# Second layer's loop: another walk of the weighted products on GpSimd, and the projection's halving and bias on ScalarE and GpSimd

## The chip, the cores and the metric

The kernel runs on one core of one Trainium2 chip. The metric is the device time of one execution in microseconds (us); the times given are medians of several runs. In the profile the engines are PE (TensorE matmul) and PEld (its weight loads), DVE (VectorE), ACT (ScalarE), POOL (GpSimd) and SP (SyncE).

## The reference

Two layers work on x of 32 sequences x 256 tokens x 128 features, 8192 tokens in all. Only the second layer is touched by the change. For each token it computes, with 16 heads of 8 elements each:

```python
qkv = einsum('bnm,fm->bnf', xn, Wqkv).reshape(b, n, 16, 24)
q, k, v = qkv[..., :8], qkv[..., 8:16], qkv[..., 16:]
scores = einsum('bnhd,bngd->bnhg', q, k) / 8     # head against head of the same token
attn = softmax(scores, axis=-1)
out = einsum('bnhg,bngd->bnhd', attn, v)
s = out.reshape(b, n, 128) @ Wproj.T + bproj
g = silu(sum_e cw[:, e] * expert_e(xn))          # 8 experts of three matmuls, top 2 gates
x = x + s * g
```

The kernel writes silu(y) as y * (1 + tanh(y / 2)) / 2. The half is taken in s: what is multiplied with the gate is s / 2 = projection * 0.5 + bproj * 0.5. The halved bias lies ready in `hbp`.

## The kernel before

The second layer is a loop over 16 blocks `i` of 512 tokens, each four tiles `t` of 128 tokens (tokens on the partitions). Each engine runs its own program, `layer1(i, p)`, once a block; a block's work is spread over neighbouring passes, and counting semaphores (`b_...`) order the engines. Instructions of one engine run in the order in which they are written. Blocks 2 to 13 are in a loop instruction on DVE, PE and POOL, the others are unrolled.

In each block, for each tile: PE computes q, k and v into a PSUM bank (`qkv1`). ACT copies k and v to SBUF (`copy_kv`, L673, two instructions: v transposed to element-major, L682, or head-major for the fourth tile, L680; k at L683). DVE multiplies q with each head's k (`product`, L1015, 2048 elements a partition), sums over the eight elements (`scores`, L1019), takes the maximum of each head (L1023) and subtracts it (L1028). ACT takes the exponential (`exps`, L671; L667 for the fourth tile). POOL multiplies the weights with v (`weigh_v`, L472).

For the first three tiles, `weigh_v` (L485) writes into `av`, laid out head, element, key, so that DVE can sum over the neighbouring keys (`sum_av`, L1050). For the fourth tile (L480) it writes `av3`, laid out key, head, element; there PE sums the 16 keys by 16 accumulating matmuls with the identity (`sum_heads`, L1326), and DVE divides by the sum (`heads_out3`, L1042). `heads_out` (L1059) does so for the first three tiles.

Then PE transposes the heads (L1168), ACT copies them (L691), and PE projects them into bank 0 (`project`, helper `token_major`, L1173). DVE's `half_sp` (L1066) reads the bank, halves it, adds `hbp` and writes `sp1`, a pass after its block's attention. POOL multiplies `sp1` with the gated expert sum `gy` (L505) and adds x (L508), both in `add_x`; SP stores the block.

Beside this the experts run: PE's `hidden1` (L1279) and `out1` (L1173), ACT's `relu_hidden` (L640) and `weigh_expert` (L647, which waits for POOL to have added the expert before last), POOL's `add_expert` (L493). ACT's `copy_wT` (L709) gives PE the transposed gates that the experts' biases need.

Of the kernel before, what the change touches and what calls it, by code (L numbers as in the profile page):

```python
# [8 lines left out]
P = 128  # L9
# [61 lines left out]
def two_layers(nc, x, w4, wo, w1b, w2, wqkv, wproj, gate, l1, l2, l3, cols, rows, b2, b3, consts, out):  # L71
# [19 lines left out]
    with ctx:  # L91
# [9 lines left out]
        def signal(name, per=1, start=0):  # L101
            return Signal(sem(name), per, start)
# [48 lines left out]
        def part(n):  # L151
            used[0] += n
            assert used[0] <= WORK
            return work[:, used[0] - n:used[0]]

        def lay(ap, pat, **kw):
            return ap.rearrange(pat, **kw)
# [38 lines left out]
        used[0] = 0  # L196
        xT = [part(NT) for _ in range(2)]
        cwb = [lay(part(TB * E), "p (j e) -> p j e", j=TB) for _ in range(2)]
        ks, vs1 = (lay(part(TB * P), "p (j c) -> p j c", j=TB) for _ in range(2))
        gates_at = used[0]  # L200
        prod = part(H * H * HD)
        av = [lay(part(H * HG * H), "p (h c g) -> p h c g", h=H, c=HG) for _ in range(2)]
# [109 lines left out]
        b_tt = signal("b_tt")  # L312
        b_th = signal("b_th")
        b_gy = signal("b_gy", 1, 1)
        b_sb = signal("b_sb", 1, 1)
        b_fin = signal("b_fin", 1, 1)
        b_out = signal("b_out")

# [109 lines left out]
        def _(pool):  # L428
            pool.sem_inc(b_ya.sem, 2)
            pool.sem_inc(b_fin.sem, 1)  # L430
            pool.sem_inc(b_gy.sem, 1)
            pool.sem_inc(b_sb.sem, 1)
            pool.sem_inc(out_done, 16)
            nc.gpsimd.memset(fill, 0.0)
            nc.gpsimd.iota(tid[:, :], pattern=[[P, NTILE]], base=0, channel_multiplier=1).then_inc(tid_ready, 1)
# [36 lines left out]
            def weigh_v(i, p, t, first):  # L472

                pool.wait_ge(b_a.sem, b_a.at(i, t + 1))
                if t == NSUM:
                    if not first:
                        pool.wait_ge(b_avp.sem, b_avp.at(i, 0))
                    a_b = A3.rearrange("p (h g) -> p g h", h=H).unsqueeze(3).to_broadcast([P, H, H, HD])
                    v_b = vs1[:, t, :].rearrange("p (g d) -> p g d", g=H).unsqueeze(2).to_broadcast([P, H, H, HD])
                    nc.gpsimd.tensor_tensor(av3.rearrange("p (g h d) -> p g h d", g=H, h=H), a_b, v_b, ALU.mult).then_inc(b_av.sem, 1)  # L480
                else:
                    a = av_of(p, t)
                    a_b = a[:, :, HD, :].unsqueeze(2).to_broadcast([P, H, HD, H])
                    v_b = vs1[:, t, :].rearrange("p (d g) -> p d g", g=H).unsqueeze(1).to_broadcast([P, H, HD, H])
                    nc.gpsimd.tensor_tensor(a[:, :, 0:HD, :], a_b, v_b, ALU.mult).then_inc(b_av.sem, 1)  # L485

            def add_expert(i, p, e):
                if e == 0:
# [11 lines left out]

            def add_x(i):

                pool.wait_ge(b_gy.sem, b_gy.at(i, 1))
                pool.wait_ge(b_sb.sem, b_sb.at(i, 1))
                nc.gpsimd.tensor_tensor(fin, sp1, gy, ALU.mult).then_inc(b_fin.sem, 1)  # L505
                pool.wait_ge(b_fin.sem, b_fin.at(i, 1))
                pool.wait_ge(out_done, i * 16 + 16)
                nc.gpsimd.tensor_tensor(obuf[:, :, :], byt(fin), x_all[:, tiles(i), :], ALU.add).then_inc(b_out.sem, 1)  # L508
# [28 lines left out]
        def _(act):  # L537
# [91 lines left out]
            def normalise1(i):  # L629
# [4 lines left out]
                    r = av_(xn1[i % 2][:, j, :], x_all[:, t, :], ACT.Identity, scale=rstd_all[:, t:t + 1], bias=nmr_all[:, t:t + 1])  # L634
                r.then_inc(b_xn.sem, 1)

            def relu_hidden(i, n, e, edge=False):
                k = hid(n, e, edge)
                act.wait_ge(b_h.sem, b_h.at(i, k))
                av_((h1s, h2s)[n - 1][e % 2][:, :], banks[4 + k % 2][:, :], ACT.Relu,  # L640
                    bias=col((C_LB1, C_LB2)[n - 1] + e)).then_inc(b_hs.sem, 1)
# [31 lines left out]
            def copy_kv(i, t, first):  # L673
                act.wait_ge(b_qkvp.sem, b_qkvp.at(i, t + 1))
                if not first:
                    act.wait_ge(b_av.sem, b_av.at(i, t + 1 - TB))
                qkv = banks[1 + t % 2][:, 0:3 * P].rearrange("p (h c) -> p h c", h=H)
                v_h = qkv[:, :, 2 * HD:3 * HD]
                if t == NSUM:
                    av_(vs1[:, t, :].rearrange("p (h d) -> p h d", h=H), v_h, ACT.Copy)  # L680
                else:
                    av_(vs1[:, t, :].rearrange("p (d h) -> p d h", h=H), v_h.rearrange("p h d -> p d h"), ACT.Copy)  # L682
                av_(ks[:, t, :].rearrange("p (h d) -> p h d", h=H), qkv[:, :, HD:2 * HD], ACT.Copy).then_inc(b_kv.sem, 1)  # L683

            def copy_xT(i):
                act.wait_ge(b_xT.sem, b_xT.at(i, 1))
# [25 lines left out]
                act.wait_ge(b_lgs, 1)  # L712
                av_(gw[1], gw[0], ACT.Exp).then_inc(b_ex, 1)

            def layer1(i, p, first=False, last=False):
                copy_kv(i, 1, first)
                expert_step(i, p, 0, first)
                hidden_step(i, 1)
                copy_wT(i)
                weigh_expert(i, p, 0)  # L720
                exps(i, p, 0, first)
                start_y(i, p, first)
                copy_kv(i, 2, first)
                expert_step(i, p, 2)
                if not first:
                    tanh1(i - 1, 1 - p)
                exps(i, p, 1, first)
                expert_step(i, p, 3)
                copy_kv(i, 3, first)
                expert_step(i, p, 4)  # L730
                exps(i, p, 2, first)
                expert_step(i, p, 5)
                if not first:
                    copy_oT(i - 1)
                if not last:
                    copy_kv(i + 1, 0, False)
                expert_step(i, p, 6)
                exps(i, p, 3, first)
                expert_step(i, p, 7, last=last)
# [9 lines left out]
            exp_gate()  # L749
            copy_kv(0, 0, True)  # L750
            relu_hidden(0, 1, 0, edge=True)
            layer1(0, 0, first=True)
            with act.Fori(0, (NB - 2) // 2) as r:
                layer1(r * 2 + 1, 1)
                layer1(r * 2 + 2, 0)
            layer1(NB - 1, 1, last=True)
            weigh_expert(NB - 1, 1, E - 1)
            tanh1(NB - 1, 1)
            copy_oT(NB - 1)

        @block.vector
        def _(dve):
# [247 lines left out]
            def product(i, t):  # L1010

                dve.wait_ge(b_kv.sem, b_kv.at(i, t + 1))
                q_b = banks[1 + t % 2][:, 0:3 * P].rearrange("p (h c) -> p h c", h=H)[:, :, 0:HD].unsqueeze(2).to_broadcast([P, H, H, HD])
                k_b = ks[:, t, :].rearrange("p (g d) -> p g d", g=H).unsqueeze(1).to_broadcast([P, H, H, HD])
                v.tensor_tensor(prod.rearrange("p (h g d) -> p h g d", h=H, g=H), q_b, k_b, ALU.mult).then_inc(b_qk.sem, 1)  # L1015

            def scores(i, t):
# [41 lines left out]
                v.tensor_tensor(o1[:, 0:NSUM * P].rearrange("p (j h d) -> p j h d", h=H, d=HD), red[:, :, :, 0:HD],  # L1059
                                rden.unsqueeze(3).to_broadcast([P, NSUM, H, HD]), ALU.mult).then_inc(b_of.sem, 1)  # L1060

            def half_sp(i):

                dve.wait_ge(b_s.sem, b_s.at(i, 1))
                dve.wait_ge(b_fin.sem, b_fin.at(i, 0))
                v.scalar_tensor_tensor(byt(sp1), byt(banks[0][:, :]), 0.5, hbp.unsqueeze(1).to_broadcast([P, TB, P]),  # L1066
                                       ALU.mult, ALU.add).then_inc(b_sb.sem, 1)

            def route():

                lg, ex, first_, second, low, eq = gw
# [30 lines left out]
            def layer1(i, p, before=2):  # L1102

                if before:
                    sum_av(i - 1, 1 - p, 2)
                product(i, 0)
                if before > 1:
                    half_sp(i - 2)
                if before:
                    denominators3(i - 1)  # L1110
                scores(i, 0)
                if before:
                    inverses(i - 1)
                maxima(i, 0)
                less_maxima(i, 0)

                product(i, 1)
                if before:
                    inverses3(i - 1)
                scores(i, 1)  # L1120
                if before > 1:
                    dve.wait_ge(b_oTp.sem, b_oTp.at(i - 2, 1))
                if before:
                    heads_out(i - 1)
                maxima(i, 1)
                less_maxima(i, 1)

                if before:
                    heads_out3(i - 1)
                sum_av(i, p, 0, not before)  # L1130
                product(i, 2)
                scores(i, 2)
                maxima(i, 2)
                less_maxima(i, 2)

                sum_av(i, p, 1, not before)
                product(i, 3)
                scores(i, 3)
                maxima(i, 3)
                less_maxima(i, 3)  # L1140
# [9 lines left out]
            layer1(NB - 2, 0)  # L1150
            layer1(NB - 1, 1)
            sum_av(NB - 1, 1, 2)
            half_sp(NB - 2)
            denominators3(NB - 1)
            inverses(NB - 1)
            inverses3(NB - 1)
            heads_out(NB - 1)
            heads_out3(NB - 1)
            half_sp(NB - 1)

        @block.tensor
        def _(pe):
# [157 lines left out]
            def sum_heads(i, before):  # L1320

                pe.wait_ge(b_av.sem, b_av.at(i, TB))
                if before > 1:
                    pe.wait_ge(b_sb.sem, b_sb.at(i - 1, 1))
                for g in range(H):
                    last = mm(banks[0][:, 0:P], ident[:, :], av3[:, g * P:(g + 1) * P], start=(g == 0), stop=(g == H - 1))  # L1326
                last.then_inc(b_avp.sem, 1)
# [110 lines left out]
```

## Time and profile before

| what | value |
|---|---|
| median of 3 runs | 1094.05 us (1091.5 to 1094.54) |
| the profiled execution's own time | 1092.51 us |
| its span, from the first to the last instruction | 1090.7 us |
| mean granted TensorE clock | 0.94 |

The profile is of one execution. Its span leaves out 1.8 us of the execution's own time. Starts are counted in us from the span's start; the second layer's loop takes about the second half of the span. A line such as "L485" is a line of the kernel before. In an answer in order of time, the number in square brackets is the idle time of the engine ahead of the instruction, and who ended it.

### The profile page before, as it was taken

To read this page: it belongs to the slowest core of one execution; us is meant where nothing else is said; L and a number is where in the kernel's file an instruction comes from. 1 tells how busy PE (TensorE), PEld (TensorE's weight loads), DVE (VectorE), ACT (ScalarE), POOL (GpSimd) and SP (SyncE) were. 2 spreads that over 40 slices of the span, in tenths; PEclk is the share of its full clock that TensorE was granted. 3 is DMA by queue.
4 is the path that set the end of the run, shared out by engine and by line. 5 is a ranking of instruction groups with operands and counts; after the bars stand their busy time and mean duration, and the time that the engine had idled before them with its cause. 6 is when DMAs were issued, how large, how long until landed. Compare 5 with 4: busy or idle time off the path is not lost.

```text
span 1090.7 us, 20556 instructions
## 1 busy us (share of the span) xinstructions
PE 974.8 (89%) x5772; PEld 739.6 (68%) x5773; DVE 859.6 (79%) x1403; ACT 633.9 (58%) x1709; POOL 655.4 (60%) x399
## 2 busy tenths in 40 slices
PE   0769999799999999972979999999999999999993
PEld 0345555499999999972955666666566666666663
DVE  6747777566666666649579999999999999999992
ACT  1335666343443434433837778777777877777771
POOL 0165555112222222220009999999999999999996
PEclk9879999899999999995569999999999999999996
DMA  9960000001111111116000000000000000000000
GB/s 260 219 189 27 27 27 27 15 24 38 36 36 34 34 33 32 34 40 151 1 1 11 11 21 10 11 20 20 20 20 20 20 0 20 20 20 20 10 11 20
DMA packets 61249, 43.29 MB, mean 40 GB/s; under 512 B 7176, under 2 KB 54674, under 8 KB 61216
## 3 DMA queue, kind: packets, MB, share of 16 engines
q1 hardware_dynamic: 56864, 34.45, 12.8%
q0 software_dynamic: 4352, 8.43, 2.4%
q8 instruction: 17, 0.28, 0.1%
q14 instruction: 16, 0.13, 0.0%
HBM read 21.03 MB, written 17.90 MB: 36 GB/s over the span
## 4 chain that ended last, share of the span: by engine, by line
PE 58%; DVE 24%; issue 6%; POOL 4%; SPq 3%; DMA 3%; ACT 2%; DVEq 0%; POOLq 0%; ACTq 0%
PE bank L1239 12%; PE bank L1250 12%; PE bank L1173 8%; PE bank L1279 8%; DVE work L1019 6%; DVE work L1015 6%; PE bank L1326 5%; PE bank L1193 4%; PE bank L1194 4%; DVE work L1050 4%; DMA xs<-work 2%; PE bank L1168 2%; SPq L367 2%; DVE bank L1023 1%; DVE st_all L774 1%
## 5 line engine op out<-in xcount | busy, mean ns | idle before, releaser
L485 POOL TENSOR_TENSOR work<-work 128x2048 f32<-128x2048 f32 x48 | 218.1, 4543 | 86.6 <-ACT work L671 86.6
L1279 PE MATMUL bank<-work,l_sb 128*128 128x512 f32 x512 | 248.2, 607 | 13.4 <-ACT work L640 12.8
L469 POOL DMA_INDIRECT gs<-work x72 | 70.2, 975 | 201.5 <-DVE work L940 181.8
L1173 PEld LDWEIGHTS bank<-l_sb,wts 128*128 128x128 f32 x1024 | 133.9, 194 | 60.5 <-issue 43.4
L647 ACT ACTIVATE work<-bank,work 128x128 f32<-128x128 f32 x512 | 147.2, 381 | 33.3 <-POOL work L493 17.4
L493 POOL TENSOR_TENSOR work<-work 128x512 f32<-128x512 f32 x128 | 163.0, 1274 | 4.8 <-ACT work L647 2.2
L1279 PEld LDWEIGHTS bank<-work,l_sb 128*128 128x128 f32 x512 | 89.1, 191 | 101.1 <-issue 49.3
L1019 DVE TENSOR_REDUCE work<-work 128x256 f32<-128x2048 f32 x64 | 145.6, 2274 | 1.2
L1015 DVE TENSOR_TENSOR work<-bank,work 128x2048 f32<-128x2048 f32 x64 | 146.0, 2282 | 0.0
L1239 PE MATMUL bank<-work 128*128 128x128 f32 x1152 | 142.1, 277 | 0.0
L1173 PE MATMUL bank<-l_sb,wts 128*128 128x128 f32 x1024 | 137.6, 278 | 4.0 <-ACT work L647 4.0
L1250 PE MATMUL bank<-wts,work 128*128 x1152 | 140.2, 275 | 0.0
L1239 PEld LDWEIGHTS bank<-work 128*128 128x128 f32 x1152 | 136.3, 194 | 0.0
L1250 PEld LDWEIGHTS bank<-wts,work 128*128 128x128 f32 x1152 | 134.2, 192 | 0.0
L1050 DVE TENSOR_REDUCE work<-work 128x144 f32<-128x2304 f32 x48 | 122.4, 2550 | 4.7 <-POOL work L485 3.7
L599 ACT ACTIVATE work<-bank 128x128 f32<-128x128 f32 x72 | 20.0, 278 | 154.7 <-PE bank L1231 154.7
L640 ACT ACTIVATE work<-bank,cols_sb 128x512 f32<-128x512 f32 x128 | 89.9, 702 | 13.2 <-PE bank L1279 13.0
L640 ACT ACTIVATE wts<-bank,cols_sb 128x512 f32<-128x512 f32 x128 | 89.9, 702 | 6.3 <-PE bank L1279 5.5
L445 POOL DMA_INDIRECT xs<-work x56 | 55.5, 990 | 54.9 <-DVE work L878 41.4
L930 DVE COPY work<-wts 128x1032 f32 x72 | 50.6, 703 | 47.0 <-issue 46.1
L946 DVE TENSOR_SCALAR work<-bank,work 128x128 f32<-128x128 f32 x288 | 80.8, 343 | 6.7 <-PE bank L1239 4.8
L1168 PE MATMUL bank<-ident,work 128*128 128x128 f32 x256 | 45.9, 320 | 44.6 <-ACT work L634 28.3
(169 smaller groups left out, 1526.8 us busy)
## 6 DMA issues: line engine op xcount, KB each, us to landing
xs<-work SPq DMA_DIRECT2D x8, 580.5 KB, 12.9
work<-xs SPq DMA_DIRECT2D x72, 64.5 KB, 1.8
x_all<-in_x SPq DMA_DIRECT2D x8, 512.0 KB, 7.2
wts<-gs SPq DMA_DIRECT2D x8, 512.0 KB, 7.2
work<-s_all SPq DMA_DIRECT2D x16, 256.0 KB, 2.3
out<-wts SPq DMA_DIRECT2D x16, 256.0 KB, 2.3
wts<-in_w1b SPq DMA_DIRECT2D x1, 2322.0 KB, 17.7
l_sb<-in_l SPq DMA_DIRECT2D x3, 512.0 KB
```

What stands on the lines that cost most here:

```text
L485: nc.gpsimd.tensor_tensor(a[:, :, 0:HD, :], a_b, v_b, ALU.mult).then_inc(b_av.sem, 1)
L493: nc.gpsimd.tensor_tensor(y[p], y[p], ysc[e % 2], ALU.add).then_inc(b_ya.sem, 1)
L640: av_((h1s, h2s)[n - 1][e % 2][:, :], banks[4 + k % 2][:, :], ACT.Relu, bias=col((C_LB1, C_LB2)[n - 1] + e)).then_inc(b_hs.sem, 1)
L647: r = av_(ysc[e % 2][:, j * P:(j + 1) * P], banks[6][:, j * P:(j + 1) * P], ACT.Copy, scale=cw[:, tile_of(i, j), e])
L946: r = v.tensor_scalar(hs[b][:, FC + c, :], banks[3 + 2 * b][:, c * P:(c + 1) * P], wc[b][:, 1, FF + c:FF + c + 1], 0.0, ALU.add, ALU.max)
L1015: v.tensor_tensor(prod.rearrange("p (h g d) -> p h g d", h=H, g=H), q_b, k_b, ALU.mult).then_inc(b_qk.sem, 1)
L1019: own_at["scores"] = own.add(v.tensor_reduce(S[t % 2], prod.rearrange("p (s d) -> p s d", d=HD), X, ALU.add))
L1050: v.tensor_reduce(red[:, t], av_of(p, t), X, ALU.add).then_inc(b_avr.sem, 1)
L1173: last = mm(dst[:, j * P:(j + 1) * P], src[:, j * P:(j + 1) * P], rhs, start=True, stop=True)
L1239: last = mm(banks[2 + 2 * b + e][:, c * P:(c + 1) * P], wc[b][:, e, c * P:(c + 1) * P], xsT[b], start=True, stop=True)
L1250: last = mm(banks[6 + b][:, 0:P], hs[b][:, n, :], w2x[:, bass.ds(cl + e, 1), c, :], start=(n == 0), stop=(n == 2 * FC - 1))
L1279: mm(banks[4 + k % 2][:, :], l_sb[n - 1][:, e, :], xT[p] if n == 1 else h1s[e % 2], start=True, stop=True).then_inc(b_h.sem, 1)
```

## The change

`weigh_v` for the first three tiles keeps the layout of `av` but walks it in another order: head, key, element in place of head, element, key. The innermost step now repeats one weight for the eight elements of v, and the results are written 16 elements apart. Keys and values are kept in one tile `kvs` (for each head eight of k and eight of v), which one ACT instruction fills. `half_sp` is gone from DVE: ACT's new `copy_sp` copies the halved projection into `sp1` (after expert step 0 of the pass two blocks later), and POOL adds `hbp` at the start of `add_x`, and then waits for its own result. PE waits for ACT's copy (`b_sp`) where it waited for DVE's. ACT's loop is unrolled for the first two blocks as on the other engines.

```diff
         cwb = [lay(part(TB * E), "p (j e) -> p j e", j=TB) for _ in range(2)]
-        ks, vs1 = (lay(part(TB * P), "p (j c) -> p j c", j=TB) for _ in range(2))
+        kvs = lay(part(TB * 2 * P), "p (j h c) -> p j h c", j=TB, h=H)
         gates_at = used[0]
...
         b_gy = signal("b_gy", 1, 1)
-        b_sb = signal("b_sb", 1, 1)
+        b_sp = signal("b_sp", 1, 1)
+        b_sb = signal("b_sb")
         b_fin = signal("b_fin", 1, 1)
...
             pool.sem_inc(b_gy.sem, 1)
-            pool.sem_inc(b_sb.sem, 1)
+            pool.sem_inc(b_sp.sem, 1)
             pool.sem_inc(out_done, 16)
...
                     a_b = A3.rearrange("p (h g) -> p g h", h=H).unsqueeze(3).to_broadcast([P, H, H, HD])
-                    v_b = vs1[:, t, :].rearrange("p (g d) -> p g d", g=H).unsqueeze(2).to_broadcast([P, H, H, HD])
+                    v_b = kvs[:, t, :, HD:2 * HD].unsqueeze(2).to_broadcast([P, H, H, HD])
                     nc.gpsimd.tensor_tensor(av3.rearrange("p (g h d) -> p g h d", g=H, h=H), a_b, v_b, ALU.mult).then_inc(b_av.sem, 1)
...
                     a = av_of(p, t)
-                    a_b = a[:, :, HD, :].unsqueeze(2).to_broadcast([P, H, HD, H])
-                    v_b = vs1[:, t, :].rearrange("p (d g) -> p d g", g=H).unsqueeze(1).to_broadcast([P, H, HD, H])
-                    nc.gpsimd.tensor_tensor(a[:, :, 0:HD, :], a_b, v_b, ALU.mult).then_inc(b_av.sem, 1)
+                    a_b = a[:, :, HD, :].unsqueeze(3).to_broadcast([P, H, H, HD])
+                    v_b = kvs[:, t, :, HD:2 * HD].unsqueeze(1).to_broadcast([P, H, H, HD])
+                    nc.gpsimd.tensor_tensor(a[:, :, 0:HD, :].rearrange("p h d g -> p h g d"), a_b, v_b, ALU.mult).then_inc(b_av.sem, 1)
 
...
 
+                pool.wait_ge(b_sp.sem, b_sp.at(i, 1))
+                nc.gpsimd.tensor_tensor(byt(sp1), byt(sp1), hbp.unsqueeze(1).to_broadcast([P, TB, P]), ALU.add).then_inc(b_sb.sem, 1)
                 pool.wait_ge(b_gy.sem, b_gy.at(i, 1))
...
 
+            def copy_sp(i):
+
+                act.wait_ge(b_s.sem, b_s.at(i, 1))
+                act.wait_ge(b_fin.sem, b_fin.at(i, 0))
+                av_(sp1, banks[0][:, :], ACT.Copy, scale=0.5).then_inc(b_sp.sem, 1)
+
             def relu_hidden(i, n, e, edge=False):
...
                     act.wait_ge(b_av.sem, b_av.at(i, t + 1 - TB))
-                qkv = banks[1 + t % 2][:, 0:3 * P].rearrange("p (h c) -> p h c", h=H)
-                v_h = qkv[:, :, 2 * HD:3 * HD]
-                if t == NSUM:
-                    av_(vs1[:, t, :].rearrange("p (h d) -> p h d", h=H), v_h, ACT.Copy)
-                else:
-                    av_(vs1[:, t, :].rearrange("p (d h) -> p d h", h=H), v_h.rearrange("p h d -> p d h"), ACT.Copy)
-                av_(ks[:, t, :].rearrange("p (h d) -> p h d", h=H), qkv[:, :, HD:2 * HD], ACT.Copy).then_inc(b_kv.sem, 1)
+                av_(kvs[:, t], banks[1 + t % 2][:, 0:3 * P].rearrange("p (h c) -> p h c", h=H)[:, :, HD:3 * HD], ACT.Copy).then_inc(b_kv.sem, 1)
 
...
 
-            def layer1(i, p, first=False, last=False):
+            def layer1(i, p, before=2, last=False):
+                first = not before
                 copy_kv(i, 1, first)
                 expert_step(i, p, 0, first)
+                if before > 1:
+                    copy_sp(i - 2)
                 hidden_step(i, 1)
...
             relu_hidden(0, 1, 0, edge=True)
-            layer1(0, 0, first=True)
-            with act.Fori(0, (NB - 2) // 2) as r:
+            layer1(0, 0, before=0)
+            layer1(1, 1, before=1)
+            with act.Fori(1, (NB - 2) // 2) as r:
+                layer1(r * 2, 0)
                 layer1(r * 2 + 1, 1)
-                layer1(r * 2 + 2, 0)
+            layer1(NB - 2, 0)
             layer1(NB - 1, 1, last=True)
             weigh_expert(NB - 1, 1, E - 1)
+            copy_sp(NB - 2)
             tanh1(NB - 1, 1)
             copy_oT(NB - 1)
+            copy_sp(NB - 1)
 
...
                 q_b = banks[1 + t % 2][:, 0:3 * P].rearrange("p (h c) -> p h c", h=H)[:, :, 0:HD].unsqueeze(2).to_broadcast([P, H, H, HD])
-                k_b = ks[:, t, :].rearrange("p (g d) -> p g d", g=H).unsqueeze(1).to_broadcast([P, H, H, HD])
+                k_b = kvs[:, t, :, 0:HD].unsqueeze(1).to_broadcast([P, H, H, HD])
                 v.tensor_tensor(prod.rearrange("p (h g d) -> p h g d", h=H, g=H), q_b, k_b, ALU.mult).then_inc(b_qk.sem, 1)
...
                                 rden.unsqueeze(3).to_broadcast([P, NSUM, H, HD]), ALU.mult).then_inc(b_of.sem, 1)
-
-            def half_sp(i):
-
-                dve.wait_ge(b_s.sem, b_s.at(i, 1))
-                dve.wait_ge(b_fin.sem, b_fin.at(i, 0))
-                v.scalar_tensor_tensor(byt(sp1), byt(banks[0][:, :]), 0.5, hbp.unsqueeze(1).to_broadcast([P, TB, P]),
-                                       ALU.mult, ALU.add).then_inc(b_sb.sem, 1)
 
...
                 product(i, 0)
-                if before > 1:
-                    half_sp(i - 2)
                 if before:
...
             sum_av(NB - 1, 1, 2)
-            half_sp(NB - 2)
             denominators3(NB - 1)
...
             heads_out3(NB - 1)
-            half_sp(NB - 1)
 
...
                 if before > 1:
-                    pe.wait_ge(b_sb.sem, b_sb.at(i - 1, 1))
+                    pe.wait_ge(b_sp.sem, b_sp.at(i - 1, 1))
                 for g in range(H):
...
```

## Rows read from the trace of the kernel before

**Rows 1.** The page, busy time of each engine over the whole span
```profile
PE 974.8 (89%) x5772; PEld 739.6 (68%) x5773; DVE 859.6 (79%) x1403; ACT 633.9 (58%) x1709; POOL 655.4 (60%) x399
```

**Rows 2.** Waits from 540 us on: who for whom, total us, times, longest
```profile
DVE work L1050 <- POOL work L485: 3.7, 11, 0.4
```

**Rows 3.** POOL in order of time, one block: start, duration, instruction, idle before
```profile
734.48 4.54 POOL L485 TENSOR_TENSOR work<-work 128x2048 f32<-128x2048 f32 x1
738.98 1.26 POOL L493 TENSOR_TENSOR work<-work 128x512 f32<-128x512 f32 x1
740.21 1.27 POOL L505 TENSOR_TENSOR wts<-wts,work 128x512 f32<-128x512 f32 x1
741.76 1.27 POOL L508 TENSOR_TENSOR wts<-wts,x_all 128x512 f32<-128x512 f32 x1 [0.28 <-POOL wts L505]
...
751.28 4.07 POOL L480 TENSOR_TENSOR wts<-work 128x2048 f32<-128x2048 f32 x1
755.33 1.26 POOL L493 TENSOR_TENSOR work<-work 128x512 f32<-128x512 f32 x1
```

**Rows 4.** POOL in order of time, earlier and later in the stage
```profile
632.34 4.55 POOL L485 TENSOR_TENSOR work<-work 128x2048 f32<-128x2048 f32 x1 [1.21 <-ACT work L671]
...
1035.92 4.08 POOL L480 TENSOR_TENSOR wts<-work 128x2048 f32<-128x2048 f32 x1
```

**Rows 5.** The chain that ended last, about one block: start, length, what
```profile
749.74 1.98 PE bank L1279 x4
...
763.90 0.30 DVE work L1042
```

**Rows 6.** DVE in order of time: two instructions in the stage
```profile
638.08 0.29 DVE L1042 TENSOR_TENSOR work<-bank,work 128x128 f32<-128x128 f32 x1 [0.58 <-PE bank L1326]
...
812.08 2.55 DVE L1050 TENSOR_REDUCE work<-work 128x144 f32<-128x2304 f32 x1 [0.40 <-POOL work L485]
```

**Rows 7.** POOL's groups by line and shape: busy us, mean ns, idle before
```profile
L485 POOL TENSOR_TENSOR work<-work 128x2048 f32<-128x2048 f32 x48 | 218.1, 4543 | 86.6 <-ACT work L671 86.6
...
L480 POOL TENSOR_TENSOR wts<-work 128x2048 f32<-128x2048 f32 x16 | 65.3, 4081 | 0.7 <-ACT work L667 0.7
...
L434 POOL MEMSET work<- 128x1161 f32 x1 | 1.1, 1067 | 0.7 <-POOLq L1432 0.7
```

**Rows 8.** ACT in order of time, within the same block
```profile
743.34 0.63 ACT L691 ACTIVATE work<-bank 128x512 f32<-128x512 f32 x1
...
751.18 0.29 ACT L682 ACTIVATE work<-bank 128x128 f32<-128x128 f32 x1
...
751.49 0.73 ACT L640 ACTIVATE work<-bank,cols_sb 128x512 f32<-128x512 f32 x1
...
754.96 0.57 ACT L709 ACTIVATE wts<-bank 8x512 f32<-8x512 f32 x1
756.80 1.14 ACT L647 ACTIVATE work<-bank,work 128x128 f32<-128x128 f32 x4 [1.27 <-POOL work L493]
```

**Rows 9.** PE in order of time: the experts' biases in that block
```profile
756.24 1.15 PE L1173 MATMUL bank<-b_sb,wts 8*128 8x128 f32 x8
```

**Rows 10.** All engines in order of time, the end of the kernel
```profile
1064.73 0.42 ACT L667 ACTIVATE work<-work 128x256 f32<-128x256 f32 x1 [2.63 <-DVE work L1028]
...
1067.37 4.05 POOL L480 TENSOR_TENSOR wts<-work 128x2048 f32<-128x2048 f32 x1
...
1069.53 1.14 ACT L647 ACTIVATE work<-bank,work 128x128 f32<-128x128 f32 x4 [2.23 <-PE bank L1173]
...
1071.47 6.34 PE L1326 MATMUL bank<-wts,ident 128*128 128x128 f32 x32 [1.99 <-POOL wts L480]
...
1080.73 0.69 DVE L1066 SCALAR_TENSOR_TENSOR wts<-bank,work 128x512 f32<-128x512 f32 x1 [2.59 <-PE bank L1173]
1081.57 1.26 POOL L505 TENSOR_TENSOR wts<-wts,work 128x512 f32<-128x512 f32 x1 [2.68 <-DVE wts L1066]
1082.91 1.26 POOL L508 TENSOR_TENSOR wts<-wts,x_all 128x512 f32<-128x512 f32 x1
```

## The prediction

> **What bounds the kernel now.** I read the page first, then the second layer's stage (from about 600 us to the end) by waits, by order of time on each engine, and by the chain that ended last. The page gives PE 89%, DVE 79%, POOL 60% of the span [rows 1]; POOL looks idle only because the first layer hardly uses it. The waits say something else: in the stage DVE comes to wait for POOL's weighted products (L485) eleven times, up to 0.4 us [rows 2], though DVE is the busier of the two on the page.
>
> In order of time one block on POOL is gapless: three weighted products of L485, one of L480, eight expert additions, the gate, and the two steps L505 and L508; the only hole is the 0.28 us in which L508 waits for L505's result [rows 3]. POOL's last wait for another engine ends at 632.34 [rows 4] (only the very end, with nothing left to do, has another); from there to the end it is its own pace that counts. From its L480 at 751.28 to the one at 1035.92 there are nine blocks, 31.63 us each [rows 3, 4].
>
> A second loop is nearly as tight: DVE from L1042 through its last scores, ACT's exponential and relu, PE from 749.74 without a gap to the end of the sixteen sums of L1326, and DVE's next L1042 at 763.90 [rows 5]. From the L1042 at 638.08 [rows 6] to that one are four blocks, 31.455 us each. So the loop of PE and DVE leads at first, POOL falls 0.17 to 0.19 us further behind in each block, and later POOL sets the pace. The reader should see two limits 0.2 us apart, and that POOL's work counts in every block of its gapless run.
>
> **Part 1: the new walk of L485.** 42 of the 48 products lie behind 632.34 (blocks 2 to 15, three each). Now they read both operands and write in runs of neighbours, 4543 ns each. The new order is head, key, element: the weight is repeated over the innermost eight elements, the values are read in runs of eight, the result is written one element every 16. No row shows POOL writing like this in a large instruction. The nearest row for the reads is L480: it too repeats the weight over the innermost eight and reads values in runs of eight, writes contiguously, and takes 4081 ns [rows 7]. From start to next start it is 4.50 us for L485 (734.48 to 738.98) and 4.05 for L480 (751.28 to 755.33) [rows 3], so 0.45 less.
>
> Bounds of one product: below, L480's price, or less still, since the weights now come from neighbouring addresses and not 16 apart (how much less no row says; what stops the gain is the other loop, see the second rival). Above, the contiguous fill of 1161 elements at 1067 ns is about 0.92 us per thousand, 1.88 us for 2048 [rows 7]; if strided writes could not overlap with the reads at all, a product would be 4.08 + 1.88 = 5.96 us. I take L480's 4.08: it is the row nearest in reads, and 2048 elements in 4.08 us leave 2.0 ns for each, over twice what a contiguous write takes by itself. 42 x 0.45 = 18.9 us saved on POOL; at the outer bound 42 x 1.42 = 60 us more.
>
> The values that L480 reads now lie 16 apart from head to head, in the same runs of eight; I cost that at nothing, as the walk inside is the same.
>
> The Trainium skill speaks against this part: the page SBUF — State Buffer, section "Door 1: The DMA port swizzle", says that accesses crossing to a new 16-byte line each pay a penalty, and GPSIMD Engine Reference, section 7, gives 2.9 in place of 1.9 cycles an element for reads more than 8 bytes apart. If writes paid alike, an estimate from that page is 2048 x 2.9 cycles at 1.2 GHz = 4.95 us a product, and the total would be some 39 us above now instead of 1.3. No run here shows either yet; the rule speaks of reads, and these writes are the ones that are spread.
>
> **Part 2: the bias on POOL.** add_x gets one more 128x512 addition ahead of L505, and L505 has to wait for its result. In the loop L505 to L508 is 1.55 us from start to start (740.21 to 741.76), with a 0.28 us hole [rows 3]; in the unrolled last block the same pair takes 1.34 (1081.57 to 1082.91) [rows 10]. The difference belongs to the counts and addresses that the loop computes between the wait and L508; L505's operands are fixed, so I take 1.35 for the new pair, and 1.55 as the upper end. It falls on POOL in blocks 2 to 15: 14 x 1.35 = 18.9 us, at most 21.7. The queue behind it: the block's later additions and products, for which ACT and DVE wait. Its own new wait, for ACT's copy, never stalls: ACT's copy comes about at 754 and POOL's add_x of that block one round after 740.21, near 771.8, with 17 us between.
>
> **Part 3: the halving on ACT, off DVE.** DVE loses L1066, 0.69 us [rows 10]. That buys nothing: it stands in the half of DVE's block that ends by waiting for PE's sums (0.58 us of idle before L1042 [rows 6]); what is late next is still PE or POOL, and the wait only gets longer. ACT gains a 128x512 copy from PSUM, 0.63 us as L691 has it [rows 8], after expert step 0, ahead of the relus and of L709 at 754.96. L709 ends at 755.53, and PE wants it at 756.24 [rows 8, 9]: 0.71 us of cover against 0.63. Just behind it, at 756.80, ACT sits 1.27 us waiting for POOL anyway [rows 8], so nothing later moves. Cost nothing; were the cover gone (about 0.1 us late), PE's part of the second loop would grow by that in each block, still under POOL's pace. PE's new wait for that copy before L1326 (760.2) has five microseconds of slack.
>
> **Part 4: keys and values in one copy.** Two copies of 128x128 take 0.31 us from the first start to what follows (751.18 to 751.49 [rows 8]); one of 128x256, as the exponential L667, lasts 0.42 [rows 10] and ends when the second copy ended before. Between 0.1 lost and 0.15 saved on an engine that waits 1.27 us in each block: nothing. DVE's product reads keys in runs of eight 16 apart and its partner from PSUM as before; unchanged.
>
> **Part 5: the end.** There the chain is PE's projection, L1066 at 1080.73, L505 at 1081.57, L508 [rows 10]. In its place: ACT's copy (0.63 for 0.69), then POOL's addition and the wait for it (1.35), then L505. That is 1.35 - 0.06 = 1.3 us longer, with nothing to hide it. One thing more could come late there: PE's last sums wait for ACT's copy of block 14, which now stands behind ACT's last weighing. That ends at 1070.67, so the copy at 1071.3, and the sums start at 1071.47, behind L480 [rows 10]: covered, by 0.2 us; if not, that much is added once.
>
> **Sum.** -18.9 + 18.9 + 1.3 = +1.3 us. The profiled execution took 1092.51 us (span 1090.7 and 1.8 around it), so 1093.8; the runs' median is 1.5 us above it, so on the median's scale 1095.4. With the bias at 1.55 it is +4.1, or 1098.2.
>
> **The rivals.**
> First, slower: the spread writes show. Place: the 42 products on POOL, which has no gap to take it. It decides early: 0.05 us above 4.08 is 2 us more, and together with the end passes 0.3%. If the writes eat the whole gain (4.54 us), it is 18.9 + 1.3 = +20 us, 1114; at the outer bound 59.6 + 18.9 + 1.3 = +80, 1174. For it: no POOL instruction here writes spread, and the element price would have to hide it. Against: the room of 2.0 ns against 0.9. The rule quoted in part 1 is this rival's.
> Second, faster than L480: the weights repeat from neighbouring addresses. Below about 4.0 us POOL stops being the limit, and the loop of PE and DVE is. The gain is then capped: L480 of the last block starts at 1067.37 though its exponential ended at 1065.15 (2.2 us of lag) [rows 10], and DVE's waits for L485 begin at 812.08 [rows 6], so POOL paced some eight blocks, 8 x 0.19 = 1.5; less 1.3 at the end, -2.4 us: 1091.7. For it: L480 itself beat L485 by its walk. Against: what floor lies under 4.08 no row shows.
> Third, the change does what DVE's relief suggests and the time follows DVE: 0.6 us in 14 blocks, 1086. Against: DVE's idle before L1042 shows that it isn't the end of that half. I fold it into the second with a small share.
>
> **How the numbers follow.** A measurement of this kernel can tell about 0.3%, 3.3 us, from no change. Forecast (the trade on POOL is even): 0.48, times 1092 to 1099; 0.40 of it within 0.3%, 0.08 slower where the bias costs the loop's price. First rival: 0.27, all slower; 0.17 of it above 1120 (a product over 4.68 us). Second and third: 0.25, of which 0.18 within 0.3% and 0.07 faster. So faster 0.07, same 0.58, slower 0.35. The range 1090 to 1120 leaves out 0.17 above and 0.03 below; the forecast's own is 1092 to 1099.
>
> **What would show it.** In the profile after: L485 at 4.05 to 4.1 us, one more 128x512 addition on POOL ahead of L505 with a hole of 0.1 to 0.3 us behind it; POOL still gapless at 31.6 to 31.9 us a block; DVE's wait before L1042 0.6 us longer; ACT's new copy at about 0.6 us with no wait of PE for L709; the end 1.3 us longer from PE's last projection to L508. Wrong it would be by L485's duration above all: 0.1 us there is 4 us in the total, either down to the cap or up without one.

## The result and the profile after

The changed kernel takes 1096.74 us (median of 12 runs, 1094.93 to 1100.22) against 1092.09 for the kernel before in the same runs: ratio 1.0043, 95% interval 1.0033 to 1.0054, so 4.65 us slower. The profiled execution took 1095.63 us (span 1093.8), 3.1 us more than that of before. Lines of the changed kernel: L486 is the weighted product of the first three tiles, L481 that of the fourth, L505 the new bias addition, L508 and L511 the old pair of `add_x`; L644 is ACT's new copy, L686 the one copy of keys and values; L1052 is DVE's division that waits for PE's sums (L1325).

POOL in order of time, one block after [rows 3]:

```profile
732.75 3.76 POOL L486 TENSOR_TENSOR work<-work 128x2048 f32<-128x2048 f32 x1
736.69 1.28 POOL L494 TENSOR_TENSOR work<-work 128x512 f32<-128x512 f32 x1 [0.19 <-ACT work L656]
737.93 1.28 POOL L505 TENSOR_TENSOR wts<-wts,work 128x512 f32<-128x512 f32 x1
739.35 1.27 POOL L508 TENSOR_TENSOR wts<-wts,work 128x512 f32<-128x512 f32 x1
740.99 1.27 POOL L511 TENSOR_TENSOR wts<-wts,x_all 128x512 f32<-128x512 f32 x1 [0.36 <-POOL wts L508]
...
749.73 4.05 POOL L481 TENSOR_TENSOR wts<-work 128x2048 f32<-128x2048 f32 x1
...
759.41 3.76 POOL L486 TENSOR_TENSOR work<-work 128x2048 f32<-128x2048 f32 x1 [1.94 <-ACT work L680]
```

The product takes 3.76 us where it took 4.54, the bias 1.42 from its start to that of L508, and POOL has a hole in each block in which it waits for ACT (1.94 us here, about 0.5 in every other block). POOL is no longer the limit. What is, DVE's divisions show in order of time [rows 5, 6] (the first five of the loop, and the last):

```profile
637.36 0.29 DVE L1052 TENSOR_TENSOR work<-bank,work 128x128 f32<-128x128 f32 x1 [1.27 <-PE bank L1325]
668.81 0.29 DVE L1052 TENSOR_TENSOR work<-bank,work 128x128 f32<-128x128 f32 x1 [1.18 <-PE bank L1325]
701.33 0.29 DVE L1052 TENSOR_TENSOR work<-bank,work 128x128 f32<-128x128 f32 x1 [2.00 <-PE bank L1325]
732.78 0.29 DVE L1052 TENSOR_TENSOR work<-bank,work 128x128 f32<-128x128 f32 x1 [1.18 <-PE bank L1325]
765.74 0.29 DVE L1052 TENSOR_TENSOR work<-bank,work 128x128 f32<-128x128 f32 x1 [2.47 <-PE bank L1325]
...
1052.11 0.29 DVE L1052 TENSOR_TENSOR work<-bank,work 128x128 f32<-128x128 f32 x1 [1.09 <-PE bank L1325]
```

Every other step is 31.45 us (668.81 - 637.36, 732.78 - 701.33), the loop of PE and DVE; the steps between are 32.5 to 33.0 (701.33 - 668.81, 765.74 - 732.78). Over the 13 steps the trace has 414.75 us; 13 x 31.455 are 408.9, so 5.8 us are lost in five steps. ACT and PE in order of time within one of them:

```profile
752.65 0.38 ACT L686 ACTIVATE work<-bank 128x256 f32<-128x256 f32 x1 [1.00 <-issue]
...
754.82 1.14 ACT L656 ACTIVATE work<-bank,work 128x128 f32<-128x128 f32 x4 [0.64 <-issue]
755.84 0.62 ACT L644 ACTIVATE wts<-bank 128x512 f32<-128x512 f32 x1
...
757.46 0.57 ACT L712 ACTIVATE wts<-bank 8x512 f32<-8x512 f32 x1
```

```profile
753.66 1.98 PE L1278 MATMUL bank<-work,l_sb 128*128 128x512 f32 x4 [0.71 <-ACT work L649]
...
758.08 1.15 PE L1172 MATMUL bank<-b_sb,wts 8*128 8x128 f32 x8 [0.25 <-ACT wts L712]
```

ACT stands still for 1.00 us at L686, waiting for nothing that the profile shows. L686 there is the first instruction of ACT's loop body, and such holes of 0.83 to 1.00 us are in blocks 4, 6, 8, 10 and 12 alone, where ACT has branched back; together they are 4.5 us. A second hole follows in the same blocks, ahead of the weighing L656: 0.64 us above, 0.34 to 0.48 in the other four, 2.15 in all. It also stands in the loop's first pass, before any branch back:

```profile
626.45 1.14 ACT L656 ACTIVATE work<-bank,work 128x128 f32<-128x128 f32 x4 [0.34 <-issue]
```

PE, which has no gap in the undisturbed loop from 749.74 on [rows 5], now waits for ACT twice. In the page, the instruction packets of one queue have grown (the page does not say whose queue it is); the first line is of the kernel before, the second of the one after (packets, MB, share):

```profile
q14 instruction: 16, 0.13, 0.0%
```

```profile
q14 instruction: 42, 0.34, 0.1%
```

The end, all engines in order of time [rows 10]:

```profile
1068.92 4.05 POOL L481 TENSOR_TENSOR wts<-work 128x2048 f32<-128x2048 f32 x1
...
1072.78 0.61 ACT L644 ACTIVATE wts<-bank 128x512 f32<-128x512 f32 x1
...
1073.54 6.15 PE L1325 MATMUL bank<-wts,ident 128*128 128x128 f32 x32 [1.81 <-ACT wts L644]
...
1082.61 0.60 ACT L644 ACTIVATE wts<-bank 128x512 f32<-128x512 f32 x1 [1.25 <-PE bank L1172]
1083.29 1.26 POOL L505 TENSOR_TENSOR wts<-wts,work 128x512 f32<-128x512 f32 x1 [1.45 <-ACT wts L644]
1084.69 1.26 POOL L508 TENSOR_TENSOR wts<-wts,work 128x512 f32<-128x512 f32 x1
```

With DVE's last division of the loop in the kernel before, in order of time, the whole difference can be laid out:

```profile
1048.41 0.29 DVE L1042 TENSOR_TENSOR work<-bank,work 128x128 f32<-128x128 f32 x1 [0.25 <-PE bank L1326]
```

| stretch | before | after | difference, us |
|---|---|---|---|
| to the division of block 2's pass | 638.08 | 637.36 | -0.7 |
| 13 blocks at the pace of PE and DVE (31.455) in place of POOL's | 410.3 | 408.9 | -1.4 |
| what the five blocks with ACT's holes lose | 0 | 5.8 | +5.8 |
| from the last division of the loop to the last fourth-tile product | 18.96 | 16.81 | -2.15 |
| from there to PE's last sums | 4.10 | 4.62 | +0.5 |
| the sums and what follows, to the halving | 9.26 | 9.07 | -0.2 |
| from the halving's start to that of fin (L505 before, L508 after) | 0.84 | 2.08 | +1.2 |

That sums to +3.05, and the spans differ by 3.1. The cheap products gained what the second rival said; the holes took it, and more.

### The profile page after: what moved, and what is told of

It reads as the page before. It is cut to its first block, busy times and chain, and to the rows that moved or that the text cites. A ratio compares the mean times of both kernels' runs of the same rounds, so it can differ in the third digit from the quotient of the medians.

```text
span 1093.8 us, 20384 instructions
## 1 busy us (share of the span) xinstructions
PE 975.2 (89%) x5772; PEld 740.3 (68%) x5773; DVE 849.4 (78%) x1387; ACT 641.4 (59%) x1661; POOL 638.9 (58%) x415
## 4 chain that ended last, share of the span: by engine, by line
PE 57%; DVE 25%; issue 6%; ACT 3%; SPq 3%; DMA 3%; POOL 2%; ACTq 0%; DVEq 0%; POOLq 0%
PE bank L1238 12%; PE bank L1249 12%; PE bank L1172 8%; PE bank L1278 7%; DVE work L1029 7%; DVE work L1025 6%; PE bank L1325 5%; DVE work L1060 4%; PE bank L1192 4%; PE bank L1193 4%; DMA xs<-work 2%; PE bank L1167 2%; SPq L368 2%; DVE bank L1033 1%; DVE st_all L784 1%
## 5 line engine op out<-in xcount | busy, mean ns | idle before, releaser
L486 POOL TENSOR_TENSOR work<-work 128x2048 f32<-128x2048 f32 x48 | 180.6, 3763 | 98.7 <-ACT work L680 98.7
L494 POOL TENSOR_TENSOR work<-work 128x512 f32<-128x512 f32 x128 | 162.9, 1273 | 11.0 <-ACT work L656 8.5
L656 ACT ACTIVATE work<-bank,work 128x128 f32<-128x128 f32 x512 | 146.8, 378 | 19.8 <-PE bank L1172 17.1
```

The costliest lines, as they stand in the source:

```text
L486: nc.gpsimd.tensor_tensor(a[:, :, 0:HD, :].rearrange("p h d g -> p h g d"), a_b, v_b, ALU.mult).then_inc(b_av.sem, 1)
L494: nc.gpsimd.tensor_tensor(y[p], y[p], ysc[e % 2], ALU.add).then_inc(b_ya.sem, 1)
L656: r = av_(ysc[e % 2][:, j * P:(j + 1) * P], banks[6][:, j * P:(j + 1) * P], ACT.Copy, scale=cw[:, tile_of(i, j), e])
```

## The experiments

Theory A: the holes are the fetch of ACT's loop at its branch back, and depend on where the loop lies in the instruction stream. The change moved it: one more block is unrolled ahead of it, so that it lies at instructions 441 to 725 of the built program, 368 to 656 before. (These places are counted in the built program; the profile does not show them.) Theory B, the rival: the copy that ACT took over holds up PE.

**The loop shifted, in both kernels**

```diff
+            for _ in range(72):
+                act.sem_inc(pad_sem, 1)
             for n, (c0, c1) in enumerate(GROUPS):
                 deviations1(...)
```

In the changed kernel:

> The changed kernel with 72 semaphore increments that nothing waits for, on ACT ahead of the second layer, where ACT waits for DVE anyway. They only shift where ACT's loop lies in its instruction stream (instructions 513 to 797 in place of 441 to 725). Theory A (ACT's loop is fetched anew at each branch back, because of where it lies): the holes of 0.8 to 1.0 us ahead of the first copy of keys and values of blocks 4, 6, 8, 10 and 12 vanish, the instruction packets of ACT's queue fall from 42 to about 17, each block takes 31.46 us, and the time falls by the 5.96 us that those five blocks lost: about 0.998 of the kernel before. Theory B (the copy that ACT took over holds up PE): nothing changes, 1.004 of the kernel before.

1089.99 us, 0.9981 of the kernel before (0.9971 to 0.9991). Its page has 18 packets, and DVE's divisions in order of time are even:

```profile
q14 instruction: 18, 0.15, 0.0%
```

```profile
636.93 0.29 DVE L1055 TENSOR_TENSOR work<-bank,work 128x128 f32<-128x128 f32 x1 [1.18 <-PE bank L1328]
668.38 0.29 DVE L1055 TENSOR_TENSOR work<-bank,work 128x128 f32<-128x128 f32 x1 [1.18 <-PE bank L1328]
699.83 0.29 DVE L1055 TENSOR_TENSOR work<-bank,work 128x128 f32<-128x128 f32 x1 [0.94 <-PE bank L1328]
```

From there on no step is over 31.46 us, with ACT's copy in every block, and both kinds of hole are gone. Increments that nothing waits for made the kernel 6.75 us faster. The same in the kernel before:

> The kernel before with the same 72 increments, which move its ACT loop from 368 to 656 to where the changed kernel has it, 440 to 728. Theory A: holes of about 0.85 us appear on ACT at each branch back (odd blocks, six times) and the instruction packets rise from 16 to over 40; a stalled pair of blocks then loses 0.5 to 1.2 us against 62.9, of which POOL's slower pace hides 0.4: 1 to 5 us slower, 1.001 to 1.005. Theory B (the added copy is the cause): no holes and 1.000.

1099.55 us, 1.0065 (1.0050 to 1.0080). The page and ACT in order of time:

```profile
q14 instruction: 46, 0.38, 0.1%
```

```profile
657.57 0.28 ACT L683 ACTIVATE work<-bank 128x128 f32<-128x128 f32 x1 [1.35 <-issue]
...
722.00 0.28 ACT L683 ACTIVATE work<-bank 128x128 f32<-128x128 f32 x1 [1.51 <-issue]
```

The holes appear, six times, without any copy on ACT. So B falls, and A holds in that the place of the loop decides. That the holes are a fetch is inferred from the packets: 42 against 18 with five branches back, 46 against 16 with six. The holes are longer here (1.35 to 1.58 us) than in the changed kernel, so the loss is above the range that was expected; why they are longer was not tried.

**The loop shifted by 256**, as above with 256 increments:

> The changed kernel with 256 increments in the same place, which put ACT's loop at 697 to 981. Theory A with a step of 256 instructions, as a page of the Trainium skill has it: the loop lies towards the steps as in the changed kernel, so the five holes of 0.8 to 1.0 us ahead of the first copy of keys and values return and the instruction packets rise by about 26 again, though 72 increments took them away. If what counts is only how far into the stream the loop stands, or that anything stands ahead of it: no holes, as with 72. The time itself is of no use here, since the increments may take longer than ACT's wait hides.

ACT in order of time, and the page:

```profile
699.04 0.38 ACT L687 ACTIVATE work<-bank 128x256 f32<-128x256 f32 x1 [1.15 <-issue]
...
763.29 0.38 ACT L687 ACTIVATE work<-bank 128x256 f32<-128x256 f32 x1 [0.96 <-issue]
```

```profile
q14 instruction: 44, 0.36, 0.1%
```

The holes are back, five of 0.96 to 1.15 us, further into the stream than with 72. It is the place relative to steps of 256 that counts, as far as these five places show. The time, 1108.6 us in one run, says nothing of the holes: DVE's division of 637.36 stands at 647.59 here, so the increments themselves delay the layer by some 10 us. The Trainium skill has a rule for this (Runtime: NRT & Kernel Launch, "Instruction fetch mechanics"): instruction memory holds two pages of 256 instructions, and a branch back to a page that is no longer there waits for its fetch. The runs agree with the wait and with the step of 256: a loop of 284 to 288 instructions stalls by 0.8 to 1.6 us where it begins at 440, 441 or 697, and not at 368 or 513. They do not show which places that rule forbids. Counted from the first built instruction in pages of 256, each of these loops, stalled or not, touches two pages alone, so by the rule none of them would wait. An estimate by that rule is that some 44 to 70 instructions which the count leaves out stand ahead: then the stalled loops touch three pages and the others two. No run shows them, nor why the second hole is there before the first branch back.

**The walk alone, and the move alone.** First the new walk with the one copy of keys and values, while DVE keeps `half_sp` and ACT's loop its old form:

```diff
-                    a_b = a[:, :, HD, :].unsqueeze(2).to_broadcast([P, H, HD, H])
-                    v_b = vs1[:, t, :].rearrange("p (d g) -> p d g", g=H).unsqueeze(1).to_broadcast([P, H, HD, H])
-                    nc.gpsimd.tensor_tensor(a[:, :, 0:HD, :], a_b, v_b, ALU.mult).then_inc(b_av.sem, 1)
+                    a_b = a[:, :, HD, :].unsqueeze(3).to_broadcast([P, H, H, HD])
+                    v_b = kvs[:, t, :, HD:2 * HD].unsqueeze(1).to_broadcast([P, H, H, HD])
+                    nc.gpsimd.tensor_tensor(a[:, :, 0:HD, :].rearrange("p h d g -> p h g d"), a_b, v_b, ALU.mult).then_inc(b_av.sem, 1)
```

> The new walk of the weighted products and the one copy of keys and values alone; halving and bias stay on DVE, ACT's loop stays where it was (363 to 643). If POOL's products were the whole gain and the loop of PE and DVE the cap: products 3.76 us, POOL waits for ACT in each block, blocks at 31.46 us, no holes on ACT, the last L480-like product about 4 us earlier than before: 0.996. If DVE needed the relief to get there (the halving's 0.6 us a block on the path): blocks above 31.6 and 1.000 or more.

1088.76 us, 0.9972 (0.9963 to 0.9981), a little short of the 0.996 that was expected. DVE's divisions in order of time:

```profile
668.19 0.29 DVE L1036 TENSOR_TENSOR work<-bank,work 128x128 f32<-128x128 f32 x1 [0.58 <-PE bank L1320]
699.64 0.29 DVE L1036 TENSOR_TENSOR work<-bank,work 128x128 f32<-128x128 f32 x1 [0.35 <-PE bank L1320]
```

31.45 us a block with the halving on DVE, as with the halving on ACT. The only trace of DVE's relief is the length of its wait for PE: 0.58 here, 1.18 there. It was worth nothing at this pace. The walk alone is even 1.2 us faster than the changed kernel without holes (1089.99), about what the moved bias adds at the end in the table above.

Then halving and bias moved, with the old walk and copies (the diff of the walk undone in the changed kernel, and the 72 increments kept):

> Halving and bias moved to ACT and POOL alone, with the old walk and the old copies, and with the 72 increments so that ACT's loop has no holes. The price of the bias on POOL as the prediction has it: 1.40 us in each of blocks 2 to 15 on a POOL that has no gap, 19.6 us, and 1.3 to 1.8 at the end: 1.019. If DVE's 0.6 us were worth something, less: down to 1.011. If POOL's bias hid in waits: 1.002.

1111.86 us, 1.0186 (1.0171 to 1.0202). POOL in order of time:

```profile
743.32 1.29 POOL L506 TENSOR_TENSOR wts<-wts,work 128x512 f32<-128x512 f32 x1
744.75 1.27 POOL L509 TENSOR_TENSOR wts<-wts,work 128x512 f32<-128x512 f32 x1
...
755.89 4.08 POOL L482 TENSOR_TENSOR wts<-work 128x2048 f32<-128x2048 f32 x1
...
788.96 4.08 POOL L482 TENSOR_TENSOR wts<-work 128x2048 f32<-128x2048 f32 x1
```

33.07 us a block (788.96 - 755.89), 1.44 over POOL's old 31.63 [rows 3, 4], and the bias is 1.43 from start to start. On a POOL without gaps it costs just its own length.

**A price list of the walk**

```diff
+                    if t == 1:   # writes in runs of neighbours (comments added; the lines that set a_flat are left out)
+                        nc.gpsimd.tensor_tensor(a_flat, a_b, v_b, ALU.mult).then_inc(b_av.sem, 1)
+                        return
+                    if t == 2:   # and weights read 144 apart
+                        a_h = a[:, :, HD, :].rearrange("p h g -> p g h").unsqueeze(3).to_broadcast([P, H, H, HD])
+                        nc.gpsimd.tensor_tensor(a_flat, a_h, v_b, ALU.mult).then_inc(b_av.sem, 1)
+                        return
```

> A price list on POOL in one profile (the kernel of the shifted loop; what the second and third tile of each block sum is not attention any more, since their products are laid out otherwise; the work and the order of engines stay). First tile: the new walk with writes 16 apart, 3.76 us. Second tile: the same reads, but writes in runs of neighbours. Third tile: neighbouring writes, and the weights read 16 apart from group to group, as the fourth tile does (4.06). If spread writes cost nothing and the walk of the weights made the gap between 3.76 and 4.06: second tile 3.76, third 4.06. If spread writes cost and the cheap reads paid for more than that: second tile below 3.6, third tile below 4.0. If the gap were the spread writes being cheaper than runs: second tile 4.06.

In this edit the weights of the third tile come out of `av`, whose heads lie 9 x 16 elements apart, so they are read 144 elements apart, not 16 as the expectation has it; the fourth tile reads them 16 apart, from a tile of their own.

1090.19 us, one run. POOL's groups by line (L482 the fourth tile, L494 the third, L496 the first, L489 the second):

```profile
L482 POOL TENSOR_TENSOR wts<-work 128x2048 f32<-128x2048 f32 x16 | 65.1, 4071 | 2.5 <-ACT work L686 2.5
L494 POOL TENSOR_TENSOR work<-work 128x2048 f32<-128x2048 f32 x16 | 65.0, 4063 | 1.2 <-ACT work L690 1.2
L496 POOL TENSOR_TENSOR work<-work 128x2048 f32<-128x2048 f32 x16 | 60.3, 3769 | 89.5 <-ACT work L690 89.4
L489 POOL TENSOR_TENSOR work<-work 128x2048 f32<-128x2048 f32 x16 | 59.8, 3740 | 0.0
```

Spread writes cost 0.03 us in 2048 elements (3769 against 3740). What the prediction took for the floor of the reads, 4.06 to 4.08, was the price of weights read apart from each other: 144 apart cost 4063, which differs from the second tile in that alone, and 16 apart cost 4071, in the fourth tile's order of values. From neighbours it is 0.32 less.

**The loop of PE and DVE opened.** PE's sums one expert step earlier, in the changed kernel with the shifted loop and in the walk alone:

```diff
+                if before:
+                    sum_heads(i - 1, before)
                 expert_step(i, p, 2)
-                if before:
-                    sum_heads(i - 1, before)
                 expert_step(i, p, 3)
```

> The changed kernel with the shifted ACT loop, and PE's sixteen sums of the fourth tile one expert step earlier in PE's order (after the biases instead of after expert step 2). If the pace of 31.46 us is the loop through DVE's wait for these sums, as the prediction has it: that wait (1.2 us before each division) goes, DVE runs ahead, PE's hole of 0.79 us for the relu behind the last exponential goes, and a block takes about 30.7 to 31.0, what PE has to do: 0.988 to 0.993 of the kernel before. If PE's order around the experts sets the pace by itself: 31.46 still, 0.998.

> The new walk alone (halving and bias on DVE as before), with the sums one expert step earlier. DVE has 30.6 us of work a block here against 30.0 in the run with the bias moved. If DVE's relief is worth something once the wait for the sums is gone: slower than that run by up to 0.6 us a block, 0.990 to 0.997 of the kernel before. If PE is then the limit with 30.6: equal to it within 0.002, or better by the 1.3 us that the end is shorter.

With halving and bias moved: 1098.15 us, 1.0056 (1.0041 to 1.0071), slower than without the step. With the walk alone: 1080.81 us, 0.9901 (0.9884 to 0.9919), the best version of all, 1% below the kernel before. Both expectations failed in part: the opened loop did not speed up the kernel with the bias moved, it slowed it; and the walk alone is not equal to it or slower, but 1.6% faster. That 0.9901 lies in the range that was given for it is luck, since the reasoning was the opposite. POOL in order of time with the bias on it:

```profile
797.06 1.28 POOL L495 TENSOR_TENSOR work<-work 128x512 f32<-128x512 f32 x1 [1.12 <-ACT work L657]
798.57 3.76 POOL L487 TENSOR_TENSOR work<-work 128x2048 f32<-128x2048 f32 x1 [0.23 <-ACT work L681]
```

DVE's waits in both: with the bias on POOL it waits for the products, without it for next to nothing (us in total, times, longest):

```profile
DVE work L1063 <- POOL work L487: 25.5, 15, 2.3
```

```profile
DVE work L1044 <- POOL work L485: 0.4, 1, 0.4
```

DVE's divisions in order of time, two blocks apart, first with halving and bias moved, then with the walk alone:

```profile
762.77 0.28 DVE L1055 TENSOR_TENSOR work<-bank,work 128x128 f32<-128x128 f32 x1
...
826.89 0.28 DVE L1055 TENSOR_TENSOR work<-bank,work 128x128 f32<-128x128 f32 x1
```

```profile
758.97 0.28 DVE L1036 TENSOR_TENSOR work<-bank,work 128x128 f32<-128x128 f32 x1
...
820.75 0.28 DVE L1036 TENSOR_TENSOR work<-bank,work 128x128 f32<-128x128 f32 x1
```

The wait for the sums went in both runs. But PE's earlier sums delay the relus of expert step 2 and so ACT's weighing, for which POOL now waits 1.12 us in the midst of a block. With halving and bias moved a block takes 32.06 us, of which POOL works 30.1; with the walk alone it takes 30.89, POOL works 28.9, and DVE waits for next to nothing. So with the sums earlier the moved halving and bias cost 1.2 us a block, 17 us in all. That it is POOL's lack of room is argued from these waits: the two kernels also differ in ACT's copy and in the increments, and no run takes these apart.

## Why the prediction held where it did, and where not

- **The frame** (two limits 0.2 us apart, POOL first, the loop of PE and DVE behind it) held: when POOL became cheaper the pace went to 31.45 us and no further.
- **Part 1, the price of the product, failed.** It took 4.08 from L480 as the nearest row. That row holds one thing that the new walk has not, weights read 16 apart, and the prediction named it and gave it no price. It is worth 0.32 us a product: 3.76. So the second rival came about, with its cap of -2.4 us, not the even trade: without the holes the changed kernel stood 2.2 us below the kernel before (1089.99 against 1092.19 in the same runs). The first rival's mechanism, spread writes that show, is excluded: 0.03 us. The Trainium skill's rule for lines of 16 bytes (SBUF — State Buffer, "Door 1: The DMA port swizzle") is not borne out for these writes. The Trainium skill's 2.9 cycles an element for reads more than 8 bytes apart (GPSIMD Engine Reference, section 7) come with advice on the innermost step. No run tests that: the innermost step of the weights is 0 in the fourth tile's walk and in all of the price list, and what the list shows is 9% (4063 against 3740) for a wide step one level further out. The 39 us that part 1 works out from that section set a duration against a time from start to start; with durations it is 42 x (4.95 - 4.08) + 1.3 = 37.8.
- **Part 2** was right: 1.35 was taken for the bias, 1.42 measured in the loop and 1.40 in the unrolled end.
- **Part 3** was right for DVE (its wait before the division grew by 0.6 us) and for ACT's copy (0.61 us, no wait of PE in undisturbed blocks). What it left out was the last line of the same edit: ACT's first blocks are unrolled, and the loop behind them lies elsewhere. The prediction has no term for it, and it cost 5.8 us.
- **Part 4**: one copy takes 0.40 us, and the next instruction starts 0.28 behind it; nothing changed, as said.
- **Part 5**: the end is 1.2 us longer from the halving on, where 1.3 was said. The cover of 0.2 us for ACT's copy of block 14 was lost, and PE's sums stood 0.5 us later behind the last product. The part had said that the loss of cover would be added once; its size was not foreseen.
- **The sum** of +1.3 was the wrong case. The measured time lies in the stated range by luck, because two errors of opposite sign nearly met: the cap that was given to the second rival, and the holes that no rival had. Besides, the forecast of 1095.4 was built on a median of before of 1094.05, which with more runs is 1092.09; as differences, +1.3 was forecast and +4.65 measured. By the prediction's own line of 0.3% that is slower, to which it gave 0.35, mostly for spread writes, which cost 0.03 us.

## What to carry to other kernels

When an instruction is priced by its nearest row, list every stride in which the two differ, and give a bound for each, also downward. An edit that only changes how much is unrolled ahead of a loop moves the loop; look for holes without a cause at the first instruction behind the branch back, and a little further on, and compare the instruction packets of both pages. Before work is moved to the engine that was just made faster, ask what the next limit is: here the move of halving and bias cost 17 us once PE's order was opened, and the relief of DVE was worth nothing before that.

## What was not expected of the hardware

- A loop of 284 instructions on ACT lost 0.83 to 1.00 us at each of five branches back at one place and nothing 72 instructions further; with 256 it lost 0.96 to 1.15 again. A second hole of 0.34 to 0.64 us came and went with these.
- On POOL a product of 2048 elements took 4.54 us with both operands read in runs of sixteen, 4.06 to 4.08 with one of them repeated over the innermost eight and 16 or 144 elements apart between, 3.74 repeated and from neighbours; writing 64 bytes apart added 0.03.
